# Group stage of a vision-transformer block: another order of the same work on three engines

## The edit

The order of the steps changes on three engines; the arithmetic stays. On VectorE `maxima` comes right behind `heads_t`, then `input_low` and `gate_logits`, and only then the row norm `rows` of the group after; all three `norms` come behind `divide`; `low_q` goes ahead of `residual`. On TensorE `scores_t(0)` goes ahead of the first two `shared_up`, `values(0)` comes ahead of the third `shared_up` and of `rows_t`, and each `qkv` comes later, the last one behind `attended_rows`. On ScalarE the steps follow the same order. One step counter falls by one, since the two calls of `norms` become one.

```diff
--- before.py
+++ after.py
@@ -1021,30 +1021,31 @@
                 scores(i + 1)
                 if not first:
                     gate(i)
+                scores_t(i + 1, 0)
+                if not first:
                     shared_up(i, 0)
                     shared_up(i, 1)
-                scores_t(i + 1, 0)
+                scores_t(i + 1, 1)
+                values(i + 1, 1 - par, 0)
                 if not first:
                     shared_up(i, 2)
-                scores_t(i + 1, 1)
                 if front:
                     rows_t(i + 2, after=None if first else i)
-                values(i + 1, 1 - par, 0)
-                if front:
-                    qkv(i + 2, 0)
                 scores_t(i + 1, 2)
                 values(i + 1, 1 - par, 1)
                 if front:
-                    qkv(i + 2, 1)
+                    qkv(i + 2, 0)
                 if not first:
                     shared_rows_t(i)
                 values(i + 1, 1 - par, 2)
                 if front:
-                    qkv(i + 2, 2)
+                    qkv(i + 2, 1)
                 attended_rows(i + 1, (0, 1))
                 if not first:
                     counts(i)
                 attended_rows(i + 1, (2,))
+                if front:
+                    qkv(i + 2, 2)
                 project(i + 1, not first)
 
             turn(-1, 1, True, first=True)
@@ -1409,25 +1410,25 @@
                     experts_input_t(i)
                     input_high(i)
                     gate(i)
+                exponentials(i + 1, 0)
+                if not first:
                     shared_up(i, 0)
                     shared_up(i, 1)
-                exponentials(i + 1, 0)
+                exponentials(i + 1, 1)
                 if not first:
                     shared_up(i, 2)
                 if front:
                     rows_t(i + 2)
-                exponentials(i + 1, 1)
                 if not first:
                     shared_tanh(i)
+                exponentials(i + 1, 2)
                 if front:
                     qkv(i + 2, par, 0)
-                exponentials(i + 1, 2)
-                if front:
-                    qkv(i + 2, par, 1)
                 attended(i + 1)
                 if not first:
                     shared_rows_t(i)
                 if front:
+                    qkv(i + 2, par, 1)
                     qkv(i + 2, par, 2)
                 project(i + 1)
                 if front:
@@ -2092,13 +2093,13 @@
             def turn(i, par, loads, landed, first=False):
                 front = loads is not None
                 heads_t(i + 1)
+                maxima(i + 1)
+                if not first:
+                    input_low(i)
+                    gate_logits(i)
                 if front:
                     rows(i + 2, par, loads)
                 if not first:
-                    input_low(i)
-                maxima(i + 1)
-                if not first:
-                    gate_logits(i)
                     shared_product(i, (0, 1))
                     gate_probs(i)
                     shared_product(i, (2,))
@@ -2107,18 +2108,15 @@
                     shared_gated(i)
                     gate_experts(i)
                     choose(i)
-                if front:
-                    norms(i + 2, (0, 1))
                 divide(i + 1)
                 if not first:
                     read_counts(i)
                 if front:
-                    norms(i + 2, (2,))
+                    norms(i + 2)
                     scales(i + 2)
                     unit_qk(i + 2)
+                    low_q(i + 2)
                 residual(i + 1, 1 - par, not first)
-                if front:
-                    low_q(i + 2)
                 if not first:
                     place(i, par)
                 expert_rows(i + 1, 1 - par, landed)
@@ -2226,8 +2224,8 @@
 STEPS_OF_TOKENS = 11
 STEPS_OF_AN_IMAGE = 13
 FIRST_STEPS = IMAGES * STEPS_OF_AN_IMAGE
-STEPS_OF_FIRST_GROUP = 69
-STEPS_OF_A_GROUP = 67
+STEPS_OF_FIRST_GROUP = 68
+STEPS_OF_A_GROUP = 66
 
 
 # ---- launch: data is laid out, nothing is computed from it ----
```

## The program it belongs to

```python
h = tok(x)                                   # (64, 197, 192)
h = concatenate([cls_tok, h], axis=1)        # (64, 198, 192)
h = h + attn(layernorm(h))
h = h + ffn(layernorm(h))

def attn(x):                                 # L = 64 images, N = 198 positions, 12 heads of 16
    q, k, v = split(x @ in_proj_weight.T + in_proj_bias)
    a = softmax(normalize(q) @ normalize(k).T * exp(min(logit_scale, LOGIT_SCALE_MAX)))
    return (a @ v * head_scale) @ out_w.T + out_b

def ffn(x):
    w, idx = gate(x, gate_w, gate_b)         # softmax, best 2 of 4 groups, best 2 of 8 experts
    routed = sum of w * expert(x) over idx   # expert: swiglu((x @ W1 + B1) * (x @ W3 + B3)) @ W2 + B2
    return routed + shared_ffn(x)            # the same form with Ws1, Ws3, Ws2
```

## The kernel as it stood

| | before |
|---|---|
| time, median of 3 runs | 3821.84 us (3819.86 to 3823.04) |
| profiled execution, its own time | 3823.45 us |
| span of the profiled execution | 3821.4 us |
| mean granted TensorE clock | 0.901 |
| TensorE matmul (PE) | 3138.8 us busy, 82% of the span |
| TensorE weight load (PEld) | 2673.4 us, 70% |
| VectorE (DVE) | 2480.5 us, 65% |
| ScalarE (ACT) | 1975.7 us, 52% |
| GpSimd (POOL) | 825.0 us, 22% |

### One profiled run, no edit

How to read it: one execution, slowest core, us unless ns; L and a number is a source line. 1 busy time by engine, 2 the same in 40 slices (tenths; PEclk the granted TensorE clock), 3 DMA queues, 4 the chain that set the end, 5 groups by cost and what they waited for, 6 DMA issues and landing times.

```text
span 3821.4 us, 89929 instructions
## 1 busy us (share of the span) xinstructions
PE 3138.8 (82%) x28231; PEld 2673.4 (70%) x28232; DVE 2480.5 (65%) x8313; ACT 1975.7 (52%) x5023; POOL 825.0 (22%) x804
## 2 busy tenths in 40 slices
PE   6899989998899989977778777777777778689994
PEld 5677777777777777755666666666666666488884
DVE  4666666666666666646776777777777777666662
ACT  3455555555555555535555555555555555356663
POOL 1100000000000000011222222222222222267785
PEclk8999999999999999988888888888888888799997
DMA  2101110111001110100000000000000000166667
GB/s 72 45 24 32 32 32 25 30 32 32 30 26 32 32 32 24 32 14 23 26 25 25 25 25 25 25 25 25 25 25 25 25 25 26 45 100 101 100 103 150
DMA packets 138826, 150.45 MB, mean 39 GB/s; under 512 B 19633, under 2 KB 122049, under 8 KB 138472
## 3 DMA queue, kind: packets, MB, share of 16 engines
q1 hardware_dynamic: 96904, 107.12, 10.3%
q0 software_dynamic: 40608, 40.93, 6.9%
q10 hardware_dynamic: 1152, 0.80, 0.1%
HBM read 85.03 MB, written 73.47 MB: 41 GB/s over the span
## 4 chain that ended last, share of the span: by engine, by line
PE 50%; DVE 31%; issue 10%; ACT 5%; DVEq 1%; POOL 1%; SPq 0%; DMA 0%; POOLq 0%; ACTq 0%
PE bank L599 7%; PE bank L1106 6%; DVE row_max L1784 5%; PE bank L819 4%; PE bank L979 3%; PE bank L697 3%; PE bank L879 3%; PE bank L703 3%; PE bank L625 2%; PE bank L884 2%; ACT work_r L1198 2%; DVE work_r L1912 2%; DVE row_max L1928 2%; PE bank L1125 2%; PE bank L686 2%
## 5 line engine op out<-in xcount | busy, mean ns | idle before, releaser
L1216 ACT ACTIVATE work<-bank 99x396 f32<-99x396 f32 x768 | 346.9, 501 | 540.4 <-PE bank L703 539.5
L1784 DVE TENSOR_REDUCE row_max<-bank 99x2 bf16<-99x396 f32 x768 | 401.0, 563 | 112.2 <-PE bank L686 107.1
L1546 POOL TENSOR_TENSOR work_r<-work,work_r 99x384 fp32r<-99x384 f32 x128 | 110.0, 875 | 1461.5 <-ACT work_r L1198 1461.5
L1641 POOL DMA_INDIRECT acc<-work x216 | 338.5, 1567 | 109.4 <-ACT work L1489 55.0
L844 PE MATMUL bank<-ident_sb,work_r 128*128 128x128 f32 x1188 | 217.4, 361 | 162.9 <-DVE work_r L1912 149.5
L697 PE MATMUL bank<-work_r 128*99 128x396 f32 x768 | 318.3, 415 | 39.5 <-DVE row_max L1784 29.6
L686 PE MATMUL bank<-work_r 128*99 128x198 f32 x1536 | 262.3, 280 | 88.4 <-DVE row_max L1784 82.4
L844 PEld LDWEIGHTS bank<-ident_sb,work_r 128*128 128x128 f32 x1188 | 197.1, 192 | 185.3 <-ACT work_r L1313 89.2
L703 PEld LDWEIGHTS bank<-neg_ident,row_max 99*99 99x99 bf16 x3072 | 266.3, 127 | 42.8
L599 PE MATMUL bank<-work 128*99 128x192 f32 x1536 | 282.8, 335 | 1.2 <-ACT work L1174 1.2
L686 PEld LDWEIGHTS bank<-work_r 128*99 128x99 f32 x1536 | 178.2, 166 | 146.1 <-DVE row_max L1784 143.5
(11 more groups left out here) (239 smaller groups left out, 7748.2 us busy)
## 6 DMA issues: line engine op xcount, KB each, us to landing
work<-in_x SPq DMA_DIRECT2D x64, 588.0 KB
work<-slots SPq DMA_DIRECT2D x216, 97.0 KB
h_dram<-work SPq DMA_DIRECT2D x64, 148.5 KB
work<-h_dram SPq DMA_DIRECT2D x198, 48.0 KB, 2.1
acc<-work SPq DMA_DIRECT2D x198, 48.0 KB
out<-acc SPq DMA_DIRECT2D x4, 2376.0 KB, 20.4
acc<-work POOLq DMA_INDIRECT x216, 3.6
slots<-work,slot_i POOLq DMA_INDIRECT x198
```

The lines of the kernel that those rows point to most:

```text
L1216: act.activation(probs[:, pair_slot(u, p), b, :], bank[4 + b][0:B, 0:2 * SEQ], ACT.Exp)\
L1641: pool.indirect_dma_start(acc[:, :], bass.IndirectOffsetOnAxis(ap=xs[:, r, b, ROW - 1:ROW].bitcast(U32), axis=0), y_x[:, r, b, :], None, c ...
L1784: dve.tensor_reduce(row_max[:, u, b, 2 * p:2 * p + 2], bank[2 + b][0:B, 0:2 * SEQ].rearrange("p (e s) -> p e s", e=2), AX.X, ALU.max).then ...
```

## A guess before measuring

The group stage was taken as bound by a relay between VectorE, TensorE and ScalarE, not by either engine's busy time. 5.5 - 1.1 = 4.4 us a turn, 136 us over 31 turns, less handovers, gave 3690 us (3645 to 3775).

## Measured

The edit saved 1.6% of the run time.

| | before | after |
|---|---|---|
| time, median of 4 runs | 3821.97 us (3819.86 to 3823.04) | 3761.47 us (3753.87 to 3763.84) |
| ratio, 95% interval | | 0.9837 [0.9821, 0.9852] |
| span of the profiled execution | 3821.4 us | 3757.7 us |
| mean granted TensorE clock | 0.901 | 0.911 |

The kernel became faster by 60.5 us (1.6%), less than half of the 132 us forecast. The time lies inside the range, but the sum was wrong by a factor of two.

What follows compares the result with a forecast made beforehand.

Steps and rivals of the forecast that it cites:

- I take the whole 5.5 us as won at the start of the relay.: Start of a turn: maxima no longer wait behind VectorE's row norm and low input parts, winning 5.5 us a turn.
- The granted clock of 0.76 in that stretch [...] should rise.: TensorE at the start of a turn: without a long gap there, its clock rises from 0.76; no size given.
- Low parts ahead of the residual [...] nothing.: VectorE before the next turn: head transposes start earlier, but VectorE's own sum up to that turn stays, so no gain.
- Two norms [...] go behind the division, on the path [...]: 1.1 us.: VectorE around the division: two norms of 0.55 us leave time in which it waited anyway, costing 1.1 us a turn.
- TensorE now waits for the shared product behind the moved row norm, but by my count under a microsecond.: TensorE at the shared product: a new wait behind the moved row norm, put at under a microsecond.
- The strongest way to the other side: TensorE's queue stays full, so only the norms' 1.1 us a turn counts: 3856 us; chance of slower 0.08.

## Review

### Why the prediction was wrong

The direction was right and so was the piece of the change that earns the time. The size was wrong: 132 us were forecast, 60.5 us measured.

**Main cause of the measured outcome.** The maxima ahead of the row norm won 131 us: moved alone, with the first transposed scores ahead of the shared products, they brought the kernel from 3821.9 to 3690.5 us. The rest of the change gave 71 us of that back. Beside the kernel with these moves alone, a turn of the whole change is 2.26 us longer (46.51 against 44.25 us). From the unit norms of queries and keys to VectorE's copies of the heads, with which the next turn begins, it is 0.55 us longer; the low parts run there. TensorE's stream, from those copies to its last projection, is 1.79 us longer: 0.54 us more of waits (1.78 us ahead of the transposes of the rows, instead of 1.24 us ahead of the third shared product), and the rest goes with a lower TensorE clock, 0.864 instead of 0.903 on average from the copies to the division. The drops of the clock behind the new wait ahead of the transposes alone make 0.84 us a turn. Nearly all of the loss, 66 us, came back when the low parts alone were put behind the residual again (3695.2 us). With the low parts left where they were and matmuls that compute nothing put into TensorE's gap at the start of a turn, the kernel took 3690.5 us, at a granted clock of 0.967 and with a turn of 44.02 us. So the larger part of the loss is a lower TensorE clock, and the gap at the start of the turn is a place where it can be won back.

**"I take the whole 5.5 us as won at the start of the relay."** This step failed. It read as the gain the 5.5 us by which VectorE's row norm and low input parts kept the maxima back, but TensorE is the limit from there to the last projection, and it had worked through part of that time. What could be won was TensorE's own idle time, 2.60 us for the low input parts and 0.93 us for the gate's logits on average, plus what the clock gives. In the whole change TensorE's stream ended 2.32 us sooner a turn (31.44 to 29.12 us); with the maxima and the first transposed scores moved alone 4.11 us sooner. That this smaller change, with 131 us, came so near the forecast 132 us is luck: the terms were others.

**"The granted clock of 0.76 in that stretch [...] should rise."** In the first 10.7 us of a turn it rose from 0.76 to 0.84 in one turn and fell from 0.67 to 0.57 in the turn behind the loop's branch, and from the copies of the heads to the division it rose only from 0.810 to 0.864 on average. The prediction looked only at the idle time that the change removes. It did not ask what is left ahead of the stretch, 2.07 us of idle time on average between the head transposes and the first scores (1.41 us before the change), and 3.19 us where the loop's body begins anew, nor what the new wait inside the stretch would do. The same stretch of work took 22.8 us at a granted clock of 1.00 and 28.4 us at 0.76, a spread larger than any term of the sum. The clock is at one of two levels, 1.2 and 2.4 GHz, and the granted clock is its mean over a stretch. The Trainium skill, "TensorE: Matmul & The Clock Gate", Part 1, says of the gate that "the default state is throttled, and activity releases the throttle". The run with the gap filled agrees: granted clock 0.967 and 3690.5 us with the added matmuls, 0.864 and 3761.5 us without.

**"Low parts ahead of the residual [...] nothing."** This step failed too. VectorE's low parts took 1053 ns each instead of 935 where they run beside GpSimd's from the start, and the stretch from the unit norms to the next copies of the heads grew from 12.24 to 12.76 us, 0.5 us a turn. In this kernel they cost 66 us in all. The larger part of that went with the clock: with the low parts put back it was 0.902. One part of this is argued and not shown: with the low parts early, the head transposes start and end early, TensorE waits longer for VectorE (3.02 us from the head transposes to the first scores, 2.07 us of them idle, against 2.09 us and 1.31 us with the low parts put back), and the clock drops more often. With the maxima and the first transposed scores moved alone, the same move of the low parts lengthened the idle time alike, from 1.40 to 1.91 us, and cost just 7 us. So the gap does not explain their price by itself, and why it is so much higher in the full change stays open.

**"Two norms [...] go behind the division, on the path [...]: 1.1 us."** They were not on the path. The last norm waits for the squares of the last projection, 1.26 us, and from the end of TensorE's stream to the scales it is 1.51 us before and 1.54 us after. With two norms put back ahead of the division the kernel took 3758.3 us, where the whole change took 3761.5.

**"TensorE now waits for the shared product behind the moved row norm, but by my count under a microsecond."** It waits 1.78 us a turn ahead of the transposes of the rows, and what it waits for there is the last shared product, held up by ScalarE, which takes the second set of exponentials ahead of the copy that this product needs; in one turn of the trace VectorE waited 3.31 us for that copy. The clock behind this wait was left out as well. From the transposes of the rows to the end of the stream it was 0.88 or 0.89 in 16 of 29 turns, and this part then took 13.71 to 13.83 us; in the other 13 turns it was 1.00, and the same work took 12.26 or 12.27 us. That is 0.84 us a turn on average, beside the wait itself. The clock there was 1.00 before the change, and 0.99 or more with the maxima and the first transposed scores moved alone; neither has a wait there. In the kernels that took 3695.2 and 3690.5 us the wait was still there (1.72 and 1.61 us a turn), and the clock behind it was 0.96 and 0.97, below 1.00 in 9 and 8 turns of 29. So the wait does not bring the drop each time, and why it does in one turn and not in the next stays open.

**The strongest way to the other side**, a TensorE queue that stays full whatever is moved (3856 us), did not come: TensorE had 3.5 us of idle time a turn to give.

### What to carry to other kernels

When a step moves out of the way of a busy engine, the gain is to be read from the idle time of the engine that limits the stretch (here 3.53 us a turn) and from what its clock gives, not from the length of the step (5.5 us); read its waits, and then look for the wait that takes their place, and for the clock behind it. Where TensorE waits for another engine in each turn of a loop, compare turns of one trace by their granted clock before pricing anything: here equal work spread over 22.7 to 28.7 us. Where added matmuls made TensorE finish early ahead of such a wait, the work behind the wait took longer (7.50 instead of 6.73 us), which ate up what they won elsewhere. A part that looks free should be tried by itself.

### What was not expected of the hardware

- 19 added matmuls of 128 columns in two turns, on TensorE alone, made the kernel 71 us faster (3761.5 to 3690.5 us), by the clock of the work behind them. 48 in two turns, at other places, raised the clock where they stood (0.83 to 0.99) and left the kernel only 8 us faster (3753.3 us).
- The clock's pattern differs from turn to turn of the same program: 1.00, 0.76, 0.93 and 0.87 in four successive turns of the kernel after, with 22.8, 28.4, 24.4 and 25.8 us.
- Waits of 1.45 to 1.91 us on TensorE, behind work at a granted clock of 1.00, were followed by one of 0.88 or 0.89 over the next 13.7 to 13.8 us in 16 of 29 turns of the kernel after, and by 1.00 in the other 13, where the same work took 12.3 us. Before the change, without that wait, it was 1.00 in all 29.
- Low parts on VectorE and GpSimd at the same time slow each other. One of VectorE's takes 545 ns where GpSimd's are over, and 1053 ns on average where all three run beside GpSimd's; one of GpSimd's takes 1014 ns where VectorE's have not begun, and 1286 ns on average beside them.
